# New step orders for all engines of an attention and ternary feed-forward kernel

**Profile.** One profiled execution on the slowest core, in us unless ns is written; L12 is line 12 of the kernel. 1 busy time (PEld: TensorE's weight loads), 2 busy tenths in 40 slices (PEclk: granted clock), 3 DMA queues, 4 the chain that ended last, 5 costly groups with the idle time before them and its releaser, 6 DMA issues.

```text
span 793.2 us, 14084 instructions
## 1 busy us (share of the span) xinstructions
PE 728.7 (92%) x4678; PEld 336.3 (42%) x4678; DVE 643.9 (81%) x1389; ACT 476.2 (60%) x1030; POOL 252.9 (32%) x441
## 2 busy tenths in 40 slices
PE   4578999999988999999998999999999999999975
PEld 2324334454545343354445333455345433334434
DVE  5997998877978989886897999986898897755654
ACT  4606778666343687757443777867442678777431
POOL 3001113213357022121467221131466311213456
PEclk9899999999999999999999999999999999999989
DMA  6140000001001300001001300001000200000001
GB/s 218 26 134 1 1 1 2 1 5 38 14 1 55 107 1 1 1 1 42 14 2 41 120 1 2 1 2 41 14 1 28 80 1 2 1 1 1 1 6 48
DMA packets 19687, 20.95 MB, mean 26 GB/s; under 512 B 2720, under 2 KB 17312, under 8 KB 19616
## 3 DMA queue, kind: packets, MB, share of 16 engines
q1 hardware_dynamic: 19616, 20.06, 8.4%
HBM read 11.67 MB, written 4.19 MB: 20 GB/s over the span
## 4 chain that ended last, share of the span: by engine, by line
PE 78%; DVE 8%; ACT 6%; issue 4%; POOL 3%; DMA 1%; SPq 1%; POOLq 0%; DVEq 0%; ACTq 0%
PE psF L567 18%; PE psF L544 15%; PE psA L523 14%; PE psF L622 8%; PE psA L459 5%; PE psX L593 4%; DVE pmax L876 3%; PE psA L526 3%; PE psX L643 3%; ACT probs L730 2%; PE psX L577 2%; PE psA L643 2%; PE psX L465 1%; PE psX L586 1%; PE psA L607 1%
## 5 line engine op out<-in xcount | busy, mean ns | idle before, releaser
L876 DVE TENSOR_REDUCE pmax<-psA 128x4 f32<-128x512 f32 x576 | 365.3, 682 | 40.2 <-PE psA L523 28.9
L730 ACT ACTIVATE probs<-psF 128x512 f32<-128x512 f32 (+3 forms) x768 | 326.0, 498 | 108.2 <-PE psF L544 102.8
L523 PE MATMUL psA<-kpad,qta 128*128 128x512 bf16 x576 | 195.2, 384 | 10.8 <-DVE pmax L876 5.7
L1077 POOL TENSOR_SCALAR_AFFINE_SELECT probs<-probs 128x512 f32<-128x512 f32 x128 | 84.2, 658 | 362.4 <-ACT probs L730 356.5
L544 PE MATMUL psF<-qtb,kpad 128*128 128x512 bf16 (+3 forms) x768 | 194.1, 328 | 4.8 <-ACT probs L730 3.6
L544 PEld LDWEIGHTS psF<-qtb,kpad 128*128 128x128 bf16 x768 | 68.9, 97 | 134.4 <-ACT probs L730 85.4
L567 PE MATMUL psF<-probs,vones 128*32 128x512 f32 (+3 forms) x1152 | 116.2, 495 | 0.5 <-ACT oT L740 0.2
L523 PEld LDWEIGHTS psA<-kpad,qta 128*128 128x128 bf16 x576 | 54.2, 97 | 95.4 <-DVE pmax L876 61.8
L1094 POOL TENSOR_TENSOR probs<-gt,probs 128x512 f16<-128x512 f32 x48 | 55.3, 1156 | 46.4 <-ACT probs L767 46.0
L1046 POOL TENSOR_TENSOR rt<-ve,neghalf 128x1 f32<-128x1 f32 (+1 forms) x104 | 62.0, 596 | 8.7
L1044 POOL TENSOR_SCALAR ve<-mv 128x1 f32<-128x1 f32 (+1 forms) x104 | 20.9, 201 | 118.2 <-DVE mv L924 68.4
(11 more groups left out here) (96 smaller groups left out, 743.0 us busy)
## 6 DMA issues: line engine op xcount, KB each, us to landing
x_pre<-in_L_attn_x SPq DMA_DIRECT2D x8, 512.0 KB, 4.5
kpad<-ktall SPq DMA_DIRECT2D x64, 64.0 KB, 2.0
x_res<-in_L_attn_x SPq DMA_DIRECT2D x4, 1024.0 KB, 7.0
out<-outb SPq DMA_DIRECT2D x32, 128.0 KB, 1.7
probs<-in_L_ffn_w SPq DMA_DIRECT2D x2, 640.0 KB, 6.7
probs<-in_L_ffn_w SPq DMA_DIRECT2D x1, 704.0 KB, 8.9
wqkv<-in_L_attn_Wq SPq DMA_DIRECT2D x1, 256.0 KB, 5.0
wo<-in_L_attn_Wo SPq DMA_DIRECT2D x1, 256.0 KB, 6.8
```

The costliest lines, as they stand in the source:

```text
L523: mm = nc.tensor.matmul(psA[:, bank, :], qta[:, g % 2, qi * P:(qi + 1) * P], kpad[:, g, :, j * P:(j + 1) * P], start=True, stop=(j < qi))
L730: nc.scalar.activation(probs[:, Q % RING, h, 0:n], psF[:, U % S_BANKS, 0:n], ACT.Exp).then_inc(exp_done, 1)
L876: nc.vector.tensor_reduce(pmax[:, qi, :, j], psA[:, max_bank(g, u, banks)[0], :].rearrange("p (h k) -> p h k", h=GH), AX.X, ALU.max).then_ ...
L1077: nc.gpsimd.affine_select(out=v, in_=v, compare_op=ALU.is_ge, fill=0.0, base=0, pattern=[[0, GH], [1, P]], channel_multiplier=-1).then_inc ...
```

**Old kernel.**

| what | before |
|---|---|
| median of 3 runs | 794.43 us (793.62 to 795.75) |
| the profiled execution's own time | 795.0 us |
| its span in the trace | 793.2 us |
| busy, TensorE matmul (PE) | 728.7 us, 92% |
| busy, VectorE (DVE) | 643.9 us, 81% |
| busy, ScalarE (ACT) | 476.2 us, 60% |
| busy, GpSimd (POOL) | 252.9 us, 32% |

**Computes.**

```python
q, k, v = (ln(x) @ W + b for W, b in ((Wq, bq), (Wk, bk), (Wv, bv)))
q, k = rope(q), rope(k)                     # rounded to bf16
attn = softmax(where(causal, q @ k.T, -inf)) * 256 ** -0.5
x = x + ln((attn @ v) @ Wo + bo)
h = sigmoid(ln(x) @ quant(w1).T) * (ln(x) @ quant(w2).T)   # 256 -> 704
x = x + ln(h @ quant(w3).T)                 # 704 -> 256
```

**Modification.** In every list (START, FIRST, WHOLE, LAST) of TensorE, ScalarE, VectorE and GpSimd the letters stand in another order; how often each letter occurs is the same. The new orders were chosen for their mean over four sets of perturbed step durations. Steps, buffers, semaphores and their counts stay; only the check on psX's last reader (`x_before`), which is worked out from the list, follows the new order. The letters and the core of the diff:

```diff
 TENSOR_START = ordered((
-    "EEPEPEPEPEPEPEPPoKmmmmmmmmmmmmmWWmmmmmmmmmmmmmmmmmmmmmmmWWWWq"), START_STEPS)
+    "EEPEPEPEPEPEPEoPPKmmmmmmmmmmmmmmmmmmmWmmmmmmmmmmmmmmmmmWWWWWq"), START_STEPS)
 TENSOR_FIRST = ordered((
-    "msmsssmmsmsssmsmsmvssmmQmmsvsmmsssmsssmvvmmmvssmmmstsmsmmsssmvsmmssmmsvsssmmmssvmmssmssvssmmmssqmssv"
-    "sssmmmvvsssmmmsssmvsmssmmstssmmsssmsvvvmsmssQsmsmmvsmssmmtsmvsssmmmvmmsssmmssmmssmsssmsmmsssvvqsssvv"
-    "mssmmssmmvssmmssstmmsssvssvsssmmsssmvvsssmmmbmsssvsbmmmstmsssmmvmmsmsmsssmsmmsvmsssmmmsssvsEvsEPsssv"
-    "EqvvPEPsEPsssEPssEPssEssPssPsssvssvvvssstKtsssbvwsMMsswMssswsMMwsMsssvvsssTsMMsssvvssssMMTsssTvvvMTM"
-    "tMGbMOMwMMwGwOMMwGOGOGOTGOTMMTTMMGOGOGMdMMdMOGOMGMOGMMOMdMMdMMddNdd"), FIRST_STEPS)
+    "smsmsmsssmmmsssQmmmssvsmmmsssvvmmsssmmssvmsmssmmvmsssmmmsvmsssmmstmmvmssmmsmsvssmmmssssmmssvmsssvssm"
+    "qvmmsssmmsvmsmmsmsssvsssmmtssmmssmsssvvvsmssmmmsQmmvssmmmssvmssmmmssstmmsvmssmsmmsssvvsmsmssqssmvsss"
+    "mmsssmmsvvmmssmsmsstmssvvsssbmmsssssmsvvmsssmmsvmssmmmbmssmstmmssvsmsmsssmmsmvssmmvsssmmmssvvsEvsssE"
+    "PvqEPEPsssEPEPEsssPsssEPssPsssvvssstsssvvKtssbvwssMwsMsswsvMsMssMwssMssssssMssvsTvvsssMMsTssvMMTvvTt"
+    "MMGbMOMwMMwwGwOGOMGOGOTGMTMMTTOGOGOMGMMddMMOGMMOMGOGMMOdMMdMMMddNdd"), FIRST_STEPS)
 TENSOR_WHOLE = ordered((
-    "ssssmsmssmmsmsssmssmvmmQmmvmssmmsssmssmmvvmmssvmmmsstmmsssmmvsmsmmsssmmvmmsssmmvssmmsssvsmssmssqvssm"
-    "mssmsmssmvvmssmmmvsssmmtssmsvsssmmsmsssvvmmsssmmsQsmssmmvmmmssstmmmsssvvmsmmsssvsssmmssvsssmmmqsssvv"
-    "mssmssmvmsssmmmssmstmsssmvvsssmmssmssmvvsssbmmssvmsbmsmtmsmmssmvmssmsmssmmssmmvsssmmmsssvssEvssEPEss"
-    "qvvvssPEsPEPEssPEPssstsEsPssPsssvsssvssvvKtsssbvwssMMwMssswsssMMswMvsssvsssMMssvvTsssssvTssMvsTMMvTt"
-    "MMGbMOMwMMwGwOwGOGOMGTOGTMOMTTMMGOMMGOGMMdMMOMdGMMOGOGMOdMMdMMddNdd"), STEPS)
+    "ssmmssssmmsssmmssmvmmssQmmsssmvmsssmmmsvvmmsmvmmssmtmmsssmmvssmmssmmssmvsmmmsssmvmmsssvssmmssqssvmss"
+    "smmssmvvmssmmsstmmmssvQsssmmmsssvsssmmmssvvssmmssmmvmmssmstsmmssmmssmvssmmmsssvmssmsmssvvsssmmsqmsvv"
+    "sssmmsssmmvmsssmmstmsssmvsssmmmssbsssmvvvmssbmmmsstsmmssmsmvsmmsmsmsvmmmsssvsmsmmssmssvsEsvEsssPsssq"
+    "vvvEPssEPEsssPsssEPEsssPEsssPPssstssvvvvKtsssbvwssMMwsssMMwsssvwssMMsssvsssvsMMTssssMsssssTvvvTMMvTt"
+    "MMGbMOMwMMwwGOwMMGOGOGOGTTOMTTMMGOGMOGMdMOMMdGMMOGMOGMOMdMMdMMddNdd"), STEPS)
 TENSOR_LAST = ordered((
-    "ssmsmsssQsssmmmvssmmmssvmssmssssmmmssmvvsmmsmvmmmssstmsmmsssmmvmsmssmmmsvmmsssmmvmsssmmmsvsmssvqsmmv"
-    "sssmssmsmmssvmsssmmmsvmssstsmssmmsssvsmssmmssvmvsssQmmsvmmssmtsmmsssmvmsssmmmsvvssmsmmsssvvssmssmsmq"
-    "vvmssstsmmssmmssvsssmmssvsmmssmmsssmsmsvvmmsssmvmsssmmmbsssmmvmsssmmmsmsmssmvmbmmsssmsvtsssvsssqvvss"
-    "ssssvsssvsssssstsssvvvstssbssswssswssswssswssvvvTssvsTsssTsssssvsssvTvvGtOGbOGwOwwGOwGOGTOTTTGOdGOdG"
-    "OGOGdOGOddddd"), STEPS)
+    "sssmmssssQmmssmsvmmmsssvssmmsssmsmmvvmsmsssmmmvmmsstmsssmmmsvmmsmssmssmmvmmssmvsmmsssmsmmssvvsssqmms"
+    "svsmmsssmmmssvmmssvsssmmtsssmmsmsssmsvvvsmmsmssQsmmsvsmmmssvsmmsssmsmtmssmmssmvssmmsmsvvsssmmssmssqv"
+    "vvsmmsssmmmssstmssmmsssvvmssmmssvsssmmmsvsmsmsvmmmssbsmmsssmmsvmmmsssmvmsssmmmsbssmmsvsstssvsssqvsss"
+    "svvsssssvssstsssssvvvssstsbsswssswssswsssvvvswTsssvsssTsssssssTvsssvTvvGtOGObGwOwGwOwGOGTTTTOGOGOGdd"
+    "OGdOGOGOddddd"), STEPS)
...
 SCALAR_START = ordered((
-    "EEEEPPEEEEPPPPKWWWWWWq"), START_STEPS, SCALAR_STEPS)
+    "EEEPEEEPEPPEPPKWWWWWWq"), START_STEPS, SCALAR_STEPS)
...
 SCALAR_WHOLE = ordered((
-    "sssssssssssssQsssssssvsssssssssssssssssssssssssqsssssssvsssssssssssssssvssssQssssssssssssssssssssssq"
-    "ssssssvssssssssssssssssvssssbsbssssssssssssssssssssEssEssqEEssEEsssvEssssEsssssssssssvKbssssssssssss"
-    "ssssssssTssssTssssTvTbgpggpgTTTpgTppggpgppgpgpggppN"), STEPS, SCALAR_STEPS)
+    "ssssssssssssssssQssssvsssssssssssssssssssssssssqsssssvsssssssssssssssssssvQsssssssssssssssssssssssqs"
+    "sssssssvsssssssssssssssbvssbssssssssssssssssssssEsssssssqEEEssvsEsssssEsssEEssssssssvKsbssssssssssss"
+    "sssssssTsssssssssTTvTgbpgpggTTggTppTppgggpppggppgpN"), STEPS, SCALAR_STEPS)
...
 VECTOR_START = ordered((
-    "PPRRPPRRPPRRPoPRRzzzmmmmmmmmmmmmmmmmmmmmmmmmmmmmmmmmmmmmi"), START_STEPS)
+    "PRPRPPRRPPRRPPoRRzzzmmmmmmmmmmmmmmmmmmmmmmmmmmmmmmmmmmmmi"), START_STEPS)
...
 VECTOR_WHOLE = ordered((
-    "mmmmmmmmmmmmmmmmmmAmmmmmmmtmmmmAmmmmmmnmimmmmmmmmmmmmAAmtmmmnmmmmmmmmmmmmmmmtBAAmAmnmmmimmCmmmmmmmmm"
-    "ACtmmmBmnmCmCmmmmmmmmmmmmmmtmmmmminCCCPCRPPRPRRPPRRPPRRtntnwyMZMwrMyaZwMMxyrXZwMyrZaaxMcXMxrXaclxXcl"
-    "MclMMltnMMMgMwMyZwMyrZawxyZrXgawrxgyaZcxgrXXalcxMXclMclMlgMMggMMMMgMMgdMDdDMgMfgMfgdDMMdfDMMfdDIdDff"
+    "mmmmmmmmmmmmmmmmmmmmmmmmtmmnmmmmmmmmAmmimAmmmmmmmmmtnmmAmmmmAmmBmmmmmmmmmmmmAmACtmmmnmmCimmmmCmAmmmm"
+    "mmmmtnmmmmACBmmmmmmmmmmmmCmmmmmmmCiCtnPRCPPRPRRPPRRPPRRtntnwyZMMwryMwZMyaZrxwXyMMrZaaxcXxMXcrlMaxlXc"
+    "MclMMltnMMMgMwyMZwMyrZwayrZgxwrXaaxyXZggcxcrXaxlcXMlMclMlggMMggMMMgdMMdDDMMfMggfMMgdDMMdfDMMfdIDdDff"
     "dDdDff"), STEPS)
...
 GPSIMD_WHOLE = ordered((
-    "ssssssssssssBsssssssssBksssPssssZZZXsZXsXsXspZZZXpZXXXpppppppDDpfpfDpDffDDffDDff"), STEPS, GPSIMD_STEPS)
+    "ssssssssssssBsssssskssBssssPssssZZZXZsXXsssXpZZZXpZXXXpppppppDDfppfDpDffDDffDDff"), STEPS, GPSIMD_STEPS)
...
```

More of the change, by code:

```diff
@@ L152 @@
 SCALAR_FIRST = ordered((
-    "ssssssssssssssssssssvQsssssssssssssssssssssssssqssssssssvssssssssssssssssvssQsssssssssssssssssssssqs"
-    "ssssssvssssssssssssssssvsssbsssbssssssssssssssssEsssEssssqEEEsssEsEssssEvsssssssssvsssKbssssssssssss"
-    "ssssTssssssssTssssTvTgbgpgpgpTTggTTpppggppggpgppgpN"), FIRST_STEPS, SCALAR_STEPS)
+    "ssssssssQssssssssssssvssssssssssssssssssssssssssqssssssvsssssssssssssssvssssssssQssssssssssssssssssq"
+    "sssssssvssssssssssssssssvssssbssbssssssssssssssssssEssssEEqEEvsssEsssEEsssssssssssssvKssbsssssssssss"
@@ L156 @@
+    "ssssssssssTssssssTTvTgbpgpggpTTgTpTgppggpgppggppgpN"), FIRST_STEPS, SCALAR_STEPS)
 SCALAR_WHOLE = ordered((
-    "sssssssssssssQsssssssvsssssssssssssssssssssssssqsssssssvsssssssssssssssvssssQssssssssssssssssssssssq"
-    "ssssssvssssssssssssssssvssssbsbssssssssssssssssssssEssEssqEEssEEsssvEssssEsssssssssssvKbssssssssssss"
-    "ssssssssTssssTssssTvTbgpggpgTTTpgTppggpgppgpgpggppN"), STEPS, SCALAR_STEPS)
+    "ssssssssssssssssQssssvsssssssssssssssssssssssssqsssssvsssssssssssssssssssvQsssssssssssssssssssssssqs"
@@ L160 @@
+    "sssssssvsssssssssssssssbvssbssssssssssssssssssssEsssssssqEEEssvsEsssssEsssEEssssssssvKsbssssssssssss"
+    "sssssssTsssssssssTTvTgbpgpggTTggTppTppgggpppggppgpN"), STEPS, SCALAR_STEPS)
 SCALAR_LAST = ordered((
-    "ssssssQssssssssssssssssvsssssssssssssssssssssssqssssssssvssssssssssssssssssvsssQssssssssssssssssssss"
-    "ssqvssssssssssssssssssssvsssssssssssssssssbbssssssssssqssssssvssssssssssssvsssbssssssssssssssTsssTss"
-    "sssTssssssTvggbppgpgggTTTpTppgpggpgppggpp"), STEPS, SCALAR_STEPS)
+    "ssssssssssssssssssssvssQssssssssssssssssssssssssqsssssssvssssssssssssssvssssQsssssssssssssssssssssss"
@@ L165 @@
+    "ssqvssssssssssssssssssssvsssssssssbssssssssssbsssssssqsssssssvsssssssssssvssssbssssssssssssTssssssTs"
+    "ssssssTsssTvggpbpggpgTTTTppgpggppgpgpggpp"), STEPS, SCALAR_STEPS)
 VECTOR_START = ordered((
-    "PPRRPPRRPPRRPoPRRzzzmmmmmmmmmmmmmmmmmmmmmmmmmmmmmmmmmmmmi"), START_STEPS)
+    "PRPRPPRRPPRRPPoRRzzzmmmmmmmmmmmmmmmmmmmmmmmmmmmmmmmmmmmmi"), START_STEPS)
 VECTOR_FIRST = ordered((
-    "mmmmmmmmmmmmmmmmmmmmmmmtmmmmmnmmAAmmmmmmimmmmmmmAAmmmmmmmtnmmmmBmmmmmmAmmAAmmmmmmmtmmminmAmmBmmmmmmt"
@@ L169 @@
-    "mmmCCmCmmnmmmCmmmmmmmmmmmmmmmmmmtCnCCiPRPRCPRPPRRPPRRPRtntnwyMMZwMryZwyMaZxrXMMrwcyaaZxMMXxrXalxccXl"
-    "MclMMltnMMMgMwyMZMwyraZwyxrXZwagxyrMaZggcrxXXalxcXcMlMclMlggMMgMMMgdMdDDggffMMgMMMgdDMMdfDMMfdDIdDff"
+    "mmmmmmmmmAmmmmmmmmmmmmmAmmmmmmmtmmnmmmmmimmAmmmmmmmmmmmmtnmmmAmmmmmmmAmmmmmmtBmmmnmmmAiAmmmmmmmmAmmm"
+    "tnmBCmmCmmCCmmmmmmmmmCCmmmmmmCCmmmmmitnPPRPRRPRPPRRPPRRtntnwyZMwyrZaMwxyMXZrMMcwryaZaMxxrXaXMxlcXMMl"
+    "cclMMltnMMMgMwyMZwMrywZayxZrXwagyrZMxagxgXrcXaxlXccMlcllggMMMMMggdMMgDMMdDgMfgfMMgdMMDdMDfMMfdIDdDff"
@@ L176 @@
+    "MclMMltnMMMgMwyMZwMyrZwayrZgxwrXaaxyXZggcxcrXaxlcXMlMclMlggMMggMMMgdMMdDDMMfMggfMMgdDMMdfDMMfdIDdDff"
     "dDdDff"), STEPS)
 VECTOR_LAST = ordered((
-    "mmmmmmmmmmmmmmmmmmmmmmmmmmmmmmmmmmtmmnimmmmmmmmmmmmmmmtnmmmmmmmmmmmmmmmtnmmmmmmimmmmmmmtnmmmmmmmmmmm"
-    "mmmmmmmmmmmmmmmmmmitntntnwyZwyrZawyxZrXarcaxxXXwlycZclraxXlcltnggwyZwgraywxZygrZwayZrXxagXcrxcaXlxXc"
-    "lcllggdgDdDfgfgdgDgdDffdDdDffdDdDff"), STEPS)
+    "mmmmmmmmmmmmmmmmmmmmmmmmmmmtmmmmmmmmmnimmmmmmmmmmmmmmmtnmmmmmmmmmmmmmmmmtmmmmnmimmmmmmmmmmmmmmtnmmmm"
@@ L182 @@
+    "mmmmmmmmmmmmmmmmmmitntntnwyZwyrZawyZxrXarxcaxXXlwyZcclraxXlcltnggwyZwgrayZwgyxrZawXyrZxgaXrcxaXclxXc"
+    "lcllgggdDfdDgfdDgggfdDfdDdDffdDdDff"), STEPS)
 GPSIMD_START = ordered((
@@ L184 @@
 GPSIMD_FIRST = ordered((
-    "ssssssssssssssssssBsssBssskPssssZZZXZsXXssXsZZXZppZXXXppppppDDpppffDpDffDDffDDff"), FIRST_STEPS, GPSIMD_STEPS)
+    "sssssssssssksssssssBssBssssPssssZZXZZsXXsssXZZZppZXXXXpppppppDDpffppDDffDDffDDff"), FIRST_STEPS, GPSIMD_STEPS)
```

(4 more changed lines are left out.)

**Forecast.** The prediction took TensorE, busy for 728.7 of 793.2 us, to bound the kernel. From 794.4 us it took 3.3 us for shorter waits and added 0.4 us for the opening, giving 791.5 us, range 784 to 800 us.

**Outcome.** Run time stayed within half a per cent, down by 0.42%.

The changed kernel took 791.46 us (789.27 to 793.46, 8 runs) against 795.00 us (793.38 to 795.86, 8 runs) for the one before. The ratio is 0.9958 with a 95% interval of 0.9943 to 0.9973, which is 3.3 us less (2.1 to 4.5). The profiled execution has a span of 790.4 us; the one before had 793.2.

What follows compares the result with a forecast made beforehand.

Steps and rivals of the forecast that it cites:

- TensorE's waits for the norms: Norm and feed-forward stretch of each batch: the new order wins 3 to 3.5 us of TensorE's waits, 3.3 in the sum.
- 0.4 us lost in the opening: Opening: five instead of four weight transposes follow the last maximum, costing up to 0.5 us, 0.4 in the sum.
- In the score passes nothing is left: Score passes: TensorE is busy for all 20 us from 320 to 340 us, so no order can win there.
- The four waits of the transposes T and the down products: Waits for split, scaled rows, last norm and split hidden tile: 14.3 us over four batches, a fifth to a quarter won.

**Why the prediction was right in its time and wrong in its steps.**

The prediction gave 791.5 us, and the kernel took 791.46. The sum behind it was 3.3 us won in TensorE's waits for the norms, less 0.4 us lost in the opening. Three of its steps failed; that the time came out so closely is luck.

**The main cause.** Most of the gain comes from the first three head groups of the last batch, where scores, maxima and values are interleaved: 91.1 us before, 88.2 after. There TensorE waits less (1.9 us, summed from start to start as below) and goes in and out of value steps less often (0.7 us). With the new lists of the last batch alone, the kernel took 792.3 us, a ratio of 0.9974 (0.9963 to 0.9986), while the new order of everything behind the third group in each batch, alone, gave 1.0020 (1.0000 to 1.0040). The same stretch of batches 1 and 2 became 0.7 and 0.8 us shorter, but what follows it there 1.0 us longer, so that these batches lost 0.3 us each.

**"In the score passes nothing is left" was wrong.** It was read from a busy time of 20 us in 20 us in batch 1. There it nearly held: by the distances from start to start explained below, 0.7 us of these 20 were waits. But it was carried over to all score passes: over that batch's first three groups the waits come to 3.5 of 89.3 us, and over those of the last batch to 4.9 of 91.1. A row of the last batch before shows some idle time:

```profile
680.00:700.00 20.00, 19.39 (x120) 6.94 (x118) 16.62 (x28) 15.57 (x36) 2.54 (x4) 1.00 0.00 1
```

For the whole stretch of the last batch (617 to 708 us before, 617 to 705 after) the view by stretches gives these sums:

```profile
sum 91.00, PE 89.88 PEld 34.78 DVE 76.46 ACT 68.12 POOL 18.24; mean PE 29.96 PEld 11.59 DVE 25.49 ACT 22.71 POOL 6.08
```

```profile
sum 88.00, PE 86.68 PEld 34.72 DVE 75.62 ACT 67.36 POOL 18.33; mean PE 28.89 PEld 11.57 DVE 25.21 ACT 22.45 POOL 6.11
```

TensorE seems idle for 1.1 us before and 1.3 us after, yet the steps took 3 us less. Its records overlap: a matmul of 512 columns is written down with 0.38 us, and the next one can start 0.22 us after it. A pause of up to 0.16 us between two such matmuls is therefore booked as busy time, and of a longer one 0.16 us are hidden. TensorE's timeline before shows it (start us, us, what, idle before):

```profile
685.85 0.38 PE L523 MATMUL psA<-kpad,qta 128*128 128x512 bf16 x1
686.48 0.39 PE L523 MATMUL psA<-kpad,qta 128*128 128x512 bf16 x1 [0.24 <-DVE pmax L876]
686.70 0.81 PE L544 MATMUL psF<-qtb,kpad 128*128 128x512 bf16 x3
687.35 0.38 PE L523 MATMUL psA<-kpad,qta 128*128 128x512 bf16 x1
```

The second row starts 0.63 us behind the first instead of 0.22: 0.41 us are lost, 0.24 are shown. The three matmuls of the third row take 0.65 us up to the next start, without a pause. Summing each start-to-start distance beyond the shortest seen for that pair of steps in any trace, the waits in the last batch's stretch come to 4.9 us before and 3.0 us after. Before, some 17 pieces of 0.1 to 0.4 us make 3.2 us of it, and the rest is in smaller ones. The Trainium skill, Perfetto Trace Analysis (Identifying the Most-Contended Engine), says that matmul busy time is not a good measure of how close a kernel is to TensorE's limit, because pipelined instructions look smaller in the trace. This trace agrees on the measure: busy 89.88 of 91.00 us left room for 2.9 us. The records here look larger, though, 0.38 us for a step of 0.22, and hide waits by that.

**What the new order of the last batch saves.** By the same distances, 1.9 of the 2.9 us are waits that fell, and 1.0 us are distances without any wait. With maxima of half length the two orders lay 2.4 us apart, 1.4 of it in waits; with maxima and exponentials of half length 2.0 us apart, 0.9 of it in waits. The other 1.0 us stayed each time. So half of the waits that were won hang on how long the maxima and exponentials take; which partners the other 0.9 us were for is not traced.

The 1.0 us without waits is fixed by TensorE's sequence, mostly by how many separate runs of value steps there are. In the kernel after, one value step alone and two in a row:

```profile
668.44 0.38 PE L523 MATMUL psA<-kpad,qta 128*128 128x512 bf16 x1
668.75 1.06 PE L567 MATMUL psF<-probs,vones 128*32 128x512 f32 x8
669.75 0.50 PE L544 MATMUL psF<-qtb,kpad 128*128 128x384 bf16 x2
...
671.31 1.92 PE L567 MATMUL psF<-probs,vones 128*32 128x512 f32 x16
673.17 0.50 PE L544 MATMUL psF<-qtb,kpad 128*128 128x256 bf16 x3
```

One step takes 1.00 us up to the next start, two together 1.86 and not 2.00; and the first starts 0.31 us behind a 512-column matmul instead of 0.22. So each run costs 0.14 + 0.09 = 0.23 us besides its work. The old order has 29 runs in this stretch, the new one 26: about 0.7 us, an estimate from these rows. The value steps use 32 of the array's columns at a time (128\*32 in the rows) and the others all 128; the Trainium skill, TensorEngine Tiling (Array Packing), Key Properties, says that changing the tiling mode drains TensorE, and these 0.09 us going in and 0.14 us coming out agree with that. A change of number format alone costs nothing in these rows. The transposes of L577 are in f32 as the values are, but on all 128 columns; four of them between bf16 matmuls take 0.44 us up to the next start, or 0.11 each, and the first starts 0.21 us behind a 512-column matmul:

```profile
666.33 0.38 PE L523 MATMUL psA<-kpad,qta 128*128 128x512 bf16 x1
666.54 0.60 PE L577 MATMUL psX<-ident,oT 128*128 128x128 f32 x4
666.98 0.38 PE L523 MATMUL psA<-kpad,qta 128*128 128x512 bf16 x1
```

Another 0.3 us are only shifted: one value step less lies ahead of the stretch's end in the new order, and what follows it in the last batch took 0.35 us more. With 1.9, 0.7 and 0.3 us the 2.9 us are accounted for.

**The waits for norms, 3.3 us to be won, went the other way.** The four waits of the transposes T and the down products rose from 14.3 to 17.5 us. The part of a batch behind the third group took 1.0 us more in batches 1 and 2 (94.2 instead of 93.2 us). The sum took a fifth to a quarter of these waits as won from where the letters stand in the list (products held back, T nearer together), and that didn't tell which partner would come later.

**The opening's cost was 1.4 us, not 0.4.** With the opening lists alone new, the kernel took 795.85 us, a ratio of 1.0018 (1.0006 to 1.0031). The prediction counted only the five weight transposes behind the last maximum, and for these it was about right: they cost 0.4 us (2.7 us instead of 2.3 from the last maximum to the transposes of the queries, at full clock). What it left out is ScalarE's list. ScalarE clears a part of kpad and sums a weight ahead of the last copy of transposed tokens, which starts at 27.75 instead of 25.58 us; the last projection waits for it, and VectorE's first maximum starts 1.1 us later. That this makes up the other 1.0 us is read from the traces; no run puts the copy alone back.

**What stays open.** The stretches behind the opening, without the fall of the clock at 223 us, sum up to 2.4 us less, and the opening alone cost 1.4 us more. That would be a gain of 1.0 us, and the timed one is 3.3 us (2.1 to 4.5): 2.3 us are not accounted for. The granted clock moves: in the first 70 us it stood at half speed for 13.6 us in the execution before and for 13.6 in the one after, at other places. Nor do changes of one part add up: with every batch's lists new up to the end of its third group alone, the kernel was 0.08% faster (0.20% faster to 0.04% slower), although its trace kept the gain of 2.9 us in the last batch. With TensorE's new order of the last batch's first three groups alone, and all partners' lists old, the kernel was slower by 0.29% (0.14 to 0.44), about 2.3 us; its trace shows only 0.7 us of that in the stretch (91.8 instead of 91.1 us), where waits of 0.5 to 1.6 us stand against the shorter sequence.

**What to carry to other kernels.**

Where short matmuls follow each other closely, judge TensorE by the distance from start to start, and compare it to the shortest distance of the same pair; a busy share of 99% hid 5% of waits here. Cut two traces at the same step, not at the same time, and use an instruction whose records are complete: stretches of the same lists repeat to about 0.02 us from run to run where the clock is full, far finer than the 2 to 8 us over which the runs of one kernel spread. A view of one batch says little of another with other lists. Orders of several engines are one thing: TensorE's alone, or one half of every engine's list alone, gained nothing clear of noise or lost, while the lists of all engines for the last batch won 2.1 of the 3.3 us.

**What was not expected of the hardware.**

A run of value matmuls on 32 columns costs about 0.23 us of TensorE beside its work when matmuls on 128 columns stand around it, for one step as for two: 1.00 us for one, 1.86 us for two together. And a stall of TensorE is shown 0.16 us too short behind a 512-column matmul: 0.24 us for 0.41.
